# Attention in a two-layer block: head order, a PSUM copy and three small copies moved between engines

## The chip, the core and the metric

The kernel runs on one core of one Trainium2 chip. The core has TensorE (PE, matrix products), VectorE (DVE), ScalarE (ACT), GpSimd (POOL) and SyncE (SP), which issues the DMA transfers. Each engine works through its own queue in order, and semaphores tie the queues to each other. The metric is the device time of one execution in microseconds.

## The reference

Input is x of shape (8, 1024, 256), fp32. Four parts follow each other, each as x = x + part(layernorm(x)): an attention with 16 heads of 16 columns, an fp8-quantised linear layer, a Mamba block (convolution, selective scan, MLP) and a gated MLP. The diff touches the attention alone:

```python
q = (x @ Wq.T + bq); k = (x @ Wk.T + bk); v = (x @ Wv.T + bv)      # 16 heads of 16
scores = einsum('bihd,bjhd->bhij', q, k) / scale
logits = li[:, :, None, :] + lj[:, None, :, :] + rel_b             # 3 relations
relation_probs = softmax(logits, axis=-1)                          # per pair (i, j)
bias = einsum('bijk,hk->bhij', relation_probs, logical_bias)
gate = sigmoid(x @ gate_W.T + gate_b)
weights = softmax(scores + gate * bias, axis=-1)
out = einsum('bhij,bjhd->bihd', weights, v) @ Wo.T + bo
```

## The kernel before

The attention works on 64 tiles of 128 query rows, 8 per batch. While tile t runs through its 16 heads (step u = 0 to 15), the program also prepares the relation probabilities of tile t + 1, the value and gate rows of tile t + 8 and the query and key projections of tile t + 9, and finishes the output of the tiles before. Every engine has its own list of what it does at each u, written by hand in `body`; there is no planner. The first 9 blocks are projected ahead of the loop, and the tiles of the last batch prepare no later block (`pro` is false).

For each head, f builds the bias row in SBUF from the two relation tiles: srow = p1 * rho[h] + R0, where R0 and R1 are 128x1024 tiles in SBUF. `act_p` (L362) copies R1 into PSUM as `ps_p`, and VectorE's f (`dve_f`, L311) reads that copy and R0. On GpSimd, f (`pool_f`) is two instructions: L229 multiplies R1 by rho, L231 adds R0. `POOL_HEADS` says which heads GpSimd takes. Then s (`dve_s`, L322) adds the score row `ps_s` that TensorE made (L461), multiplies by the gate row `cur` and takes the row minimum; ScalarE's e (L390) makes the exponential, TensorE transposes it (L472), and ScalarE copies the transposed halves out (AT, L399). `ps_s` holds one head, so TensorE's score of head h + 1 waits for s of head h. `srow` has 8 buffers.

The relation probabilities of the next tile are made by a chain across the engines: rel (VectorE, L294 and L297, at u = 0 and 1), two differences (GpSimd, L204), three exponentials (ScalarE, L373 and L377), two sums (GpSimd, L209 and L212), y0 = Ln and Exp (ScalarE, L383 and L385), t (GpSimd, L216), y (VectorE, L302, at u = 11) and two products (GpSimd, L221), which give R0 and R1.

The projected queries and keys `qkf` (`dve_qk`, L268 and L270, at u = 15) are split into three bf16 parts by GpSimd during the next tile: hi (L190), rem (L192), mid (L196), lo (L198). SyncE writes the parts to DRAM (L523) and reads them back as Q of each tile (L540) and as K of a batch (L532, four groups of six loads), which is issued in the last tile of a batch. The load of x (L518) stands on the same queue. xn (L261) and stats (L253) on VectorE belong to the layernorm of the block that is prepared.

Of the kernel before, what the change touches and what calls it, by code (L numbers as in the profile page):

```python
# [18 lines left out]
NT = S // P  # L19
TILES = B * NT  # L20
DC = D // P
H = 16
# [24 lines left out]
def attention(nc, x_in, wqk, wvg, bqk, rows, ident_in, parts_d, x_out):  # L47
# [4 lines left out]

    AHEAD = NT + 1
    NROW = 8
    POOL_HEADS = (1, 4, 8, 12)
    DVE_HEADS = tuple(h for h in range(H) if h not in POOL_HEADS)
    NPH, NDH = len(POOL_HEADS), len(DVE_HEADS)
    LAG = 2
    TINY, HUGE = 1e-15, 1e15
    NAT = 2 * HG  # L60
    with ExitStack() as ctx:
# [123 lines left out]
            nc.gpsimd.tensor_tensor(rstd[:], ve[:], mhalf[:], ALU.pow).then_inc(rstd_ok, 1)  # L185

        def pool_rem(pool, p):
            alone(pool, parts_w, 16 * p + 16, pool_own)
            alone(pool, pm_free, 4 * p + 3 + 1, pool_own)
            nc.gpsimd.tensor_scalar(parts[:, 0], qkf[:], 1.0, 0.0, ALU.mult, ALU.add).then_inc(hi_ok, 1)  # L190
            alone(pool, hi_ok, p + 1, pool_own)
            nc.gpsimd.tensor_tensor(qkf[:], qkf[:], parts[:, 0], ALU.subtract).then_inc(rem_ok, 1)  # L192

        def pool_lo(pool, p):
            alone(pool, rem_ok, p + 1, pool_own)
            nc.gpsimd.tensor_scalar(parts[:, 1], qkf[:], 1.0, 0.0, ALU.mult, ALU.add).then_inc(mid_ok, 1)  # L196
            alone(pool, mid_ok, p + 1, pool_own)
            nc.gpsimd.tensor_tensor(parts[:, 2], qkf[:], parts[:, 1], ALU.subtract).then_inc(lo_ok, 1)  # L198

# [86 lines left out]
        def dve_rel(dve, t, k, step):  # L286

            d10, d20 = (Dj[:, i:i + 1, bass.ds(((t // NT) % 2) * S, S)].rearrange("p a s -> p (a s)") for i in range(2))
            a10, a20 = (cur[k][:, H + i:H + i + 1] for i in range(2))
            if step == 0:  # L290
                wait(dve, cur_ok, t + 1)
                wait(dve, p_ok, 2 * t)
                wait(dve, pm_free, 4 * (NT * (t // NT) + NT) - 1)
                nc.vector.tensor_scalar(RT[:], d10, a10, 0.0, ALU.add, ALU.max).then_inc(rel_step, 1)  # L294
            elif step == 1:
                dve.wait_ge(rel_step, 2 * t + 1)
                nc.vector.scalar_tensor_tensor(RT[:], d20, a20, RT[:], ALU.add, ALU.max).then_inc(rel_step, 1)  # L297
# [6 lines left out]
        def dve_f(dve, t, k, h):  # L304
            if h in POOL_HEADS:
                return
            r = rows_sb[h % NROW]
            if h == 0:
                wait(dve, pc_ok, t + 1)
            wait(dve, t_ok, 2 * (H * t + h) + 2)  # L310
            nc.vector.scalar_tensor_tensor(r[:], ps_p[:], rho[:, h:h + 1], R[k][0][:],  # L311
                                           ALU.mult, ALU.add).then_inc(fd_ok, 1)

        def dve_s(dve, t, k, h):
# [36 lines left out]
            act.wait_ge(eT_ok, p + 1)  # L351
            act.sem_inc(pm_free, 1)

        def act_cur(act, t, k):
            wait(act, kap_ok, t + 1)
            wait(act, a12_ok, t + 1)
            nc.scalar.copy(cur[k][:].unsqueeze(1), small[:, bass.ds(t % (2 * NT), 1), :]).then_inc(cur_ok, 1)

        def act_p(act, t, k):
            wait(act, p_ok, 2 * t + 2)  # L360
            wait(act, fd_ok, NDH * t)
            nc.scalar.copy(ps_p[:], R[k][1][:]).then_inc(pc_ok, 1)  # L362

        def act_gate(act, p, par, ib):
            wait(act, pm_free, 4 * p + 4 + 1)
# [279 lines left out]
        @block.gpsimd  # L645
        def _(pool):
            def project(pool, p, k, par, ib):
                front(pool, p)
                pool_ge(pool, p)
                pool_kappa(pool, p, par, ib)  # L650

            def front(pool, p):
                pool_rstd(pool, p)
                pool_gT(pool, p)
                pool_rem(pool, p)
                pool_lo(pool, p)

            def start(pool):
                front(pool, NT)
                pool_rel(pool, 0, 0, 0)  # L660
                pool_rel(pool, 0, 0, 1)
                pool_sum(pool, 0, 0, 0)
                pool_sum(pool, 0, 0, 1)
                pool_t(pool, 0)
                pool_p(pool, 0, 0, 0)
                pool_p(pool, 0, 0, 1)
                pool_f(pool, 0, 0, 1)

            def body(pool, t, k, par, ib, pro, post, look, before):
                pool_f(pool, t, k, 4)  # L670
                for n in range(2 * look):
                    pool_rel(pool, t + 1, 1 - k, n)
                if pro:
                    pool_rstd(pool, t + AHEAD)
                if followed(t, pro):
                    pool_rem(pool, t - 1 + AHEAD)
                pool_f(pool, t, k, 8)
                for n in range(2 * look):
                    pool_sum(pool, t + 1, 1 - k, n)
                if followed(t, pro):  # L680
                    pool_lo(pool, t - 1 + AHEAD)
                if post:
                    pool_xrb(pool, t - 1)
                pool_f(pool, t, k, 12)
                if pro:
                    pool_ge(pool, t + NT)
                if look:
                    pool_t(pool, t + 1)
                for n in range(2 * look):
                    pool_p(pool, t + 1, 1 - k, n)  # L690
                if pro:
                    pool_gT(pool, t + AHEAD)
                if look:
                    pool_f(pool, t + 1, 1 - k, 1)
                if pro:
                    pool_kappa(pool, t + NT, 1 - par, ib)

            def finish(pool):
                pool_xrb(pool, TILES - 1)

            nc.gpsimd.memset(mhalf[:], -0.5)
            for v in V:
                nc.gpsimd.memset(v[:, :, :, HD + 1:2 * HD], 0.0)
                nc.gpsimd.memset(v[:, :, :, HD:HD + 1], 1.0).then_inc(v_ok, 1)
            pool.wait_ge(v_ok, 2)
            run(pool, start, project, body, finish)

        @block.vector
        def _(dve):
# [17 lines left out]
            def body(dve, t, k, par, ib, pro, post, look, before):  # L727
                for u in range(H):
                    if u + 1 < H:
                        dve_f(dve, t, k, u + 1)  # L730
                    dve_s(dve, t, k, u)
                    if look and u < 2:
                        dve_rel(dve, t + 1, 1 - k, u)
# [13 lines left out]
                        dve_gate(dve, t + NT)  # L747
                    if pro and u == 15:
                        dve_qk(dve, t + AHEAD)
                    if look and u == 15:  # L750
                        dve_f(dve, t + 1, 1 - k, 0)

            def finish(dve):
                dve_out(dve, TILES - 2)
# [52 lines left out]
        def _(act):  # L807
            def front(act, p):
                act_xT(act, p)
                act_d(act, p)  # L810

            def project(act, p, k, par, ib):
                act_xT(act, p)
                act_d(act, p)
                act_gate(act, p, par, ib)

            def start(act):
                front(act, NT)
                for t in range(2):
                    act_cur(act, t, t)  # L820
                for step in range(3):
                    act_rel(act, 0, 0, step)
                act_y0(act, 0)
                act_p(act, 0, 0)

            def body(act, t, k, par, ib, pro, post, look, before):
                for u in range(H):
                    act_e(act, t, u)
                    if u >= LAG:
                        act_at(act, t, u - LAG)  # L830
                    elif post:
                        act_at(act, t - 1, H + u - LAG)
                    if u == 0 and (not isinstance(t, int) or t >= 2):
                        act_aT(act, t - 2)
                    if look and u in (1, 3, 4):
                        act_rel(act, t + 1, 1 - k, (1, 3, 4).index(u))
                    if post and u == 5:
                        act_o(act, t - 1)
                    if pro and u == 7:
                        act_gate(act, t + NT, 1 - par, ib)  # L840
                    if pro and u == 8:
                        act_xT(act, t + AHEAD)
                    if look and u == 8:
                        act_y0(act, t + 1)
                    if pro and u == 12:
                        act_d(act, t + AHEAD)
                    if look and u == 14:
                        act_p(act, t + 1, 1 - k)
                    if u == 15 and not (isinstance(t, int) and t >= TILES - 2):
                        act_cur(act, t + 2, k)  # L850

            def finish(act):
                for u in range(H - LAG, H):
# [10 lines left out]
        def _(pe):  # L864
# [26 lines left out]
            def body(pe, t, k, par, ib, pro, post, look, before):  # L891
# [5 lines left out]
                for u in range(H):  # L897
# [16 lines left out]
                        pe_xT(pe, p, om_next)  # L914
                    if pro and u == 9:
                        pe_d(pe, p, om_next)
                    if pro and u == 11:
                        pe_g(pe)
                    if pro and u in (13, 14):
                        pe_qk_proj(pe, p, om_next, u - 13)  # L920
                    if post and u == 15:
                        pe_aT(pe, o, 4 * p + 3 if pro else last_p)

# [1199 lines left out]
```

## Time and profile before

| | us |
|---|---|
| median of 3 runs | 6673.41 |
| lowest and highest | 6672.18, 6686.51 |
| profiled execution | 6672.18 |
| its span in the profile | 6670.4 |

The span by engine: TensorE is busy 84%, VectorE 72%, ScalarE 66%, GpSimd 56%. The first s runs at 212.7 us and the last at 3212.0 us, so the attention takes a little under half of the span. "Busy" is the time in which an instruction runs on the engine; an engine can pace a stage without being busy all of it.

### The profile page before, as it was taken

The numbers are of one execution on the slowest core, as the hardware profiler recorded it, in microseconds if no ns is written. First come the engines' busy times: TensorE is split into PE (matmuls) and PEld (weight loads), VectorE is DVE, ScalarE is ACT, GpSimd is POOL, SyncE is SP. The second block draws the span as 40 slices with busy tenths as digits, with TensorE's granted clock in tenths as the row PEclk, the third lists the DMA queues.
The fourth block names the chain that finished last, engine by engine and source line by source line (L and its number), as shares of the span: only waits on it lengthen the run. The fifth ranks groups of instructions, "written<-read, shape, count | busy, mean of one in ns | idle before, by whom it ended". The sixth has DMA issues, their size and how long they took to land. (4 is left out here: it accounts for less than half of the span.)

```text
span 6670.4 us, 125456 instructions
## 1 busy us (share of the span) xinstructions
PE 5589.2 (84%) x40354; PEld 3636.2 (55%) x40354; DVE 4778.9 (72%) x6130; ACT 4420.6 (66%) x7040; POOL 3752.2 (56%) x2177
## 2 busy tenths in 40 slices
PE   3688888888888888888535889989989988999999
PEld 3466656666666666655333444444444455666665
DVE  1788888888888888888776988888888882122121
ACT  0688888988888888899313878788787781111111
POOL 2777777877777777777222856766675581000000
PEclk7899999999999999999767999989999999999999
DMA  1212121111212111120122332232322222111110
GB/s 32 44 26 46 26 45 27 32 41 28 44 28 45 26 38 35 26 41 15 61 94 97 105 112 97 92 119 92 112 103 104 93 98 97 42 37 31 47 31 10
DMA packets 374673, 386.93 MB, mean 58 GB/s; under 512 B 223392, under 2 KB 300960, under 8 KB 374064
## 3 DMA queue, kind: packets, MB, share of 16 engines
q1 hardware_dynamic: 374064, 379.00, 19.7%
q8 instruction: 359, 5.88, 0.4%
q14 instruction: 250, 2.05, 0.1%
HBM read 293.58 MB, written 85.33 MB: 57 GB/s over the span
## 5 line engine op out<-in xcount | busy, mean ns | idle before, releaser
L322 DVE CUSTOM_DVE_ANT_0 srow<-srow,ps_s,cur 128x1024 f32<-128x1024 f32 x1024 | 1303.8, 1273 | 285.1 <-PE ps_s L461 196.1
L390 ACT ACTIVATE srow<-srow,nmax 128x1024 f32<-128x1024 f32 x1024 | 1184.7, 1157 | 271.3 <-DVE nmax L322 253.2
L399 ACT COPY AT<-ps_t 128x512 f32<-128x512 f32 x2048 | 1103.1, 594 | 83.6 <-PE ps_t L472 76.3
L1508 POOL TENSOR_TENSOR c_hc<-c_hs,c_cs 128x1024 f32<-128x1024 f32 x384 | 923.3, 2425 | 362.0 <-PE c_ps_y L1461 217.2
L472 PEld LDWEIGHTS ps_t<-ident,srow 128*128 128x128 f32 x8192 | 968.6, 143 | 263.5 <-ACT AT L399 63.6
L472 PE MATMUL ps_t<-ident,srow 128*128 128x128 f32 x8192 | 1099.4, 278 | 11.8 <-ACT AT L399 7.7
L1461 PE MATMUL c_ps_y<-c_hc,c_ident 128*128 128x512 f32 x2048 | 1006.4, 620 | 62.0 <-POOL c_hc L1508 61.4
L461 PE MATMUL ps_s<-K,Q 96*128 96x512 bf16 x2048 | 632.0, 391 | 479.8 <-DVE nmax L322 367.7
L311 DVE SCALAR_TENSOR_TENSOR srow<-ps_p,rho,R 128x1024 f32<-128x1024 f32 x768 | 975.0, 1270 | 13.7 <-ACT ps_p L362 9.2
L1772 DVE TENSOR_TENSOR_SCAN c_hs<-c_da,c_pd 128x1024 f32<-128x1024 f32 x384 | 868.2, 2279 | 149.3 <-PE c_pd L1447 125.8
L1558 ACT ACTIVATE c_sT<-c_room,c_bT 128x256 f32<-128x256 f32 x1536 | 647.8, 493 | 1.3
L231 POOL TENSOR_TENSOR srow<-srow,R 128x1024 f32<-128x1024 f32 x256 | 609.9, 2383 | 48.5 <-POOL srow L229 48.5
L484 PE MATMUL ps_o<-AT,V 128*32 128x128 f32 x16384 | 621.5, 282 | 1.1 <-issue 1.1
L1461 PEld LDWEIGHTS c_ps_y<-c_hc,c_ident 128*128 128x128 f32 x2048 | 367.1, 197 | 405.3 <-issue 288.3
L1447 PEld LDWEIGHTS c_pd<-c_ident,c_sT 128*128 128x128 f32 x3072 | 368.2, 146 | 318.8 <-issue 222.5
L1925 POOL TENSOR_TENSOR d_rstd<-d_ve,d_mhalf 128x4 f32<-128x4 f32 x16 | 16.3, 1019 | 898.8 <-DVE d_ve L957 898.8
L461 PEld LDWEIGHTS ps_s<-K,Q 96*128 96x128 bf16 x2048 | 132.9, 98 | 703.6 <-DVE nmax L322 579.0
L1500 POOL TENSOR_TENSOR c_db<-c_conv,c_bs 128x1024 f32<-128x1024 f32 x128 | 317.5, 2486 | 326.0 <-DMA c_bs<-bc_rows_d 225.2
L1549 ACT ACTIVATE c_da<-c_dt,c_a_neg 128x1024 f32<-128x1024 f32 x384 | 436.5, 1139 | 75.4 <-DVE c_hs L1772 75.1
L1447 PE MATMUL c_pd<-c_ident,c_sT 128*128 128x128 f32 x3072 | 421.4, 282 | 76.6 <-ACT c_sT L1558 61.1
L484 PEld LDWEIGHTS ps_o<-AT,V 128*32 128x32 f32 x16384 | 409.1, 111 | 136.9 <-issue 133.4
L204 POOL TENSOR_TENSOR R<-Dj,RT 128x1024 f32<-128x1024 f32 x128 | 300.9, 2372 | 311.5 <-DVE RT L297 311.5
(200 smaller groups left out, 8588.8 us busy)
## 6 DMA issues: line engine op xcount, KB each, us to landing
c_cs<-bc_rows_d SPq DMA_DIRECT2D x256, 512.0 KB, 3.8
c_bs<-bc_rows_d SPq DMA_DIRECT2D x64, 512.0 KB, 4.7
parts_d<-parts SPq DMA_DIRECT2D x65, 384.0 KB, 3.3
K<-parts_d SPq DMA_DIRECT2D x192, 128.0 KB, 4.5
Q<-parts_d SPq DMA_DIRECT2D x384, 64.0 KB, 2.9
ym_d<-c_conv SPq DMA_DIRECT2D x32, 512.0 KB, 2.7
d_ym<-ym_d SPq DMA_DIRECT2D x16, 1024.0 KB, 7.2
xt<-in_x SPq DMA_DIRECT2D x65, 128.0 KB, 3.3
```

Of the source, the lines that this page charges most:

```text
L311: nc.vector.scalar_tensor_tensor(r[:], ps_p[:], rho[:, h:h + 1], R[k][0][:], ALU.mult, ALU.add).then_inc(fd_ok, 1)
L322: nc.vector.tensor_tensor_reduce(r[:], r[:], ps_s[:], cur[k][:, h:h + 1], BIG, ALU.add, ALU.min, nmax[:, h % NROW:h % NROW + 1]).then_inc( ...
L390: nc.scalar.activation(r[:], r[:], ACT.Exp, scale=-1.0, bias=nmax[:, h % NROW:h % NROW + 1]).then_inc(e_ok, 1)
L399: nc.scalar.copy(AT[h % NAT][:, HG * half:HG * half + HG, :], ps_t[:, half]).then_inc(at_ok, 1)
L461: last = nc.tensor.matmul(ps_s[:, n * 512:(n + 1) * 512], Q6[k][:, h, :], K6[:, h, n * 512:(n + 1) * 512], start=True, stop=True)
L472: last = nc.tensor.transpose(ps_t[:, half, i, :], rows_sb[h % NROW][:, j * P:(j + 1) * P], ident[:])
L484: last = nc.tensor.matmul(ps_o[32 * i:32 * i + 32, j, :], V[par][:, n, h, :], AT[h % NAT][:, n, :], start=(n == 0), stop=(n == NT - 1))
L1447: last = nc.tensor.transpose(pd[:, c, k * P:(k + 1) * P], src[:, k, c * P:(c + 1) * P], ident[:])
L1461: last = nc.tensor.matmul(ps_y[:, c, cut], ident[:], hc[(2 * n + c) % RING][:, cut], start=n == 0, stop=n == NS - 1)
L1508: nc.gpsimd.tensor_tensor(hc[(2 * n + c) % RING][:], hs[(2 * ROWS_T.index(n) + c) % NHS][:], cs[n % RING][:], ALU.mult).then_inc(hp_ok, 1)
L1558: last = nc.scalar.activation(sT[i % NSC][:, k, :], dtxT[:, k, pair * PD:(pair + 1) * PD], ACT.Copy, scale=bT[:, k, n:n + 1])
L1772: nc.vector.tensor_tensor_scan(hs[j % NHS][:], da[c][:], pd[:, c, :], 0.0, ALU.mult, ALU.add).then_inc(h_ok, 1)
```

## The change

Heads: `POOL_HEADS` goes from (1, 4, 8, 12) to (4, 8, 12, 15). VectorE's f of head 0 of the next tile moves ahead of s of head 15, and f of heads 0 and 1 reads R1 in SBUF instead of `ps_p` (`FROM_PSUM = 2`); the copy into PSUM moves from ScalarE's u = 14 to u = 15. The copy of `cur` moves from ScalarE to VectorE, ahead of rel's first step. hi and mid move from GpSimd to ScalarE (`act_hi`, `act_mid`, at u = 0 and 3), rem moves ahead of GpSimd's differences and lo ahead of its f of head 8. ScalarE's exponentials go from u = 1, 3, 4 to 1, 4, 5, y0 from 8 to 9, `act_d` from 12 to 11. On TensorE `pe_g` goes from 11 to 10, and the two halves of the projection from 13, 14 to 12, 13.

```diff
-    POOL_HEADS = (1, 4, 8, 12)
+    POOL_HEADS = (4, 8, 12, 15)
+    FROM_PSUM = 2
...
         def pool_rem(pool, p):
-            alone(pool, parts_w, 16 * p + 16, pool_own)
-            alone(pool, pm_free, 4 * p + 3 + 1, pool_own)
-            nc.gpsimd.tensor_scalar(parts[:, 0], qkf[:], 1.0, 0.0, ALU.mult, ALU.add).then_inc(hi_ok, 1)
             alone(pool, hi_ok, p + 1, pool_own)
...
         def pool_lo(pool, p):
-            alone(pool, rem_ok, p + 1, pool_own)
-            nc.gpsimd.tensor_scalar(parts[:, 1], qkf[:], 1.0, 0.0, ALU.mult, ALU.add).then_inc(mid_ok, 1)
             alone(pool, mid_ok, p + 1, pool_own)
...
             if step == 0:
-                wait(dve, cur_ok, t + 1)
+                wait(dve, kap_ok, t + 1)
+                wait(dve, a12_ok, t + 1)
                 wait(dve, p_ok, 2 * t)
+                wait(dve, s_ok, H * (t - 1))
+                nc.vector.tensor_scalar(cur[k][:].unsqueeze(1), small[:, bass.ds(t % (2 * NT), 1), :],
+                                        1.0, None, ALU.mult).then_inc(cur_ok, 1)
+                dve.wait_ge(cur_ok, t + 1)
...
             if h == 0:
+                wait(dve, p_ok, 2 * t + 2)
+            elif h == FROM_PSUM:
                 wait(dve, pc_ok, t + 1)
+            p1 = R[k][1] if h < FROM_PSUM else ps_p
...
-            nc.vector.scalar_tensor_tensor(r[:], ps_p[:], rho[:, h:h + 1], R[k][0][:],
+            nc.vector.scalar_tensor_tensor(r[:], p1[:], rho[:, h:h + 1], R[k][0][:],
...
+        def act_hi(act, p):
+            wait(act, parts_w, 16 * p + 16)
+            wait(act, pm_free, 4 * p + 3 + 1)
+            nc.scalar.copy(parts[:, 0], qkf[:]).then_inc(hi_ok, 1)
+
+        def act_mid(act, p):
+            wait(act, rem_ok, p + 1)
+            nc.scalar.copy(parts[:, 1], qkf[:]).then_inc(mid_ok, 1)
...
-                pool_f(pool, 0, 0, 1)
...
                 pool_f(pool, t, k, 4)
+                if followed(t, pro):
+                    pool_rem(pool, t - 1 + AHEAD)
...
                 if followed(t, pro):
-                    pool_rem(pool, t - 1 + AHEAD)
+                    pool_lo(pool, t - 1 + AHEAD)
                 pool_f(pool, t, k, 8)
...
-                if followed(t, pro):
-                    pool_lo(pool, t - 1 + AHEAD)
...
-                if look:
-                    pool_f(pool, t + 1, 1 - k, 1)
+                pool_f(pool, t, k, 15)
...
                     if u + 1 < H:
                         dve_f(dve, t, k, u + 1)
+                    elif look:
+                        dve_f(dve, t + 1, 1 - k, 0)
                     dve_s(dve, t, k, u)
...
-                    if look and u == 15:
-                        dve_f(dve, t + 1, 1 - k, 0)
...
+                    if followed(t, pro) and u == 0:
+                        act_hi(act, t - 1 + AHEAD)
...
-                    if look and u in (1, 3, 4):
-                        act_rel(act, t + 1, 1 - k, (1, 3, 4).index(u))
+                    if look and u in (1, 4, 5):
+                        act_rel(act, t + 1, 1 - k, (1, 4, 5).index(u))
+                    if followed(t, pro) and u == 3:
+                        act_mid(act, t - 1 + AHEAD)
...
-                    if look and u == 8:
+                    if look and u == 9:
                         act_y0(act, t + 1)
-                    if pro and u == 12:
+                    if pro and u == 11:
                         act_d(act, t + AHEAD)
-                    if look and u == 14:
+                    if look and u == 15:
                         act_p(act, t + 1, 1 - k)
-                    if u == 15 and not (isinstance(t, int) and t >= TILES - 2):
-                        act_cur(act, t + 2, k)
...
-                    if pro and u == 11:
+                    if pro and u == 10:
                         pe_g(pe)
-                    if pro and u in (13, 14):
-                        pe_qk_proj(pe, p, om_next, u - 13)
+                    if pro and u in (12, 13):
+                        pe_qk_proj(pe, p, om_next, u - 12)
```

## Rows read from the trace of the kernel before

**Rows 1.** Stages: stretch, length, busy time (instructions) by engine, clock, DMA.
```profile
core 0: us, PE busy (x) PEld busy (x) DVE busy (x) ACT busy (x) POOL busy (x), PEclk, DMA share, GB/s
183.00:2873.00 2690.00, 2260.88 (x25852) 1647.10 (x25852) 2322.76 (x3362) 2336.71 (x3526) 2079.02 (x1354) 0.97 0.17 35
```

**Rows 2.** Timeline of VectorE, one tile: start, duration, engine, line, what [idle before].
```profile
1019.26 1.28 DVE L322 CUSTOM_DVE_ANT_0 srow<-srow,ps_s,cur 128x1024 f32<-128x1024 f32 x1 [0.28 <-DVE srow L311]
...
1020.47 0.88 DVE L294 TENSOR_SCALAR RT<-Dj,cur 128x1024 f32 x1
...
1034.70 1.60 DVE L261 TENSOR_SCALAR xn<-xt,mv,rstd 128x256 f32<-128x256 f32 x1
...
1044.96 1.27 DVE L322 CUSTOM_DVE_ANT_0 srow<-srow,ps_s,cur 128x1024 f32<-128x1024 f32 x1
...
1051.27 1.22 DVE L302 SCALAR_TENSOR_TENSOR R<-RT,R 128x1024 f32<-128x1024 f32 x1
...
1057.36 1.19 DVE L311 SCALAR_TENSOR_TENSOR srow<-ps_p,rho,R 128x1024 f32<-128x1024 f32 x1
1058.46 1.27 DVE L322 CUSTOM_DVE_ANT_0 srow<-srow,ps_s,cur 128x1024 f32<-128x1024 f32 x1
...
1061.10 1.28 DVE L322 CUSTOM_DVE_ANT_0 srow<-srow,ps_s,cur 128x1024 f32<-128x1024 f32 x1 [1.35 <-PE ps_s L461]
...
1062.71 0.61 DVE L268 SCALAR_TENSOR_TENSOR qkf<-ps_m,b_qk,eT 128x128 f32<-128x128 f32 x2 [0.33 <-PE ps_m L427]
...
1063.57 1.27 DVE L311 SCALAR_TENSOR_TENSOR srow<-ps_p,rho,R 128x1024 f32<-128x1024 f32 x1
1065.13 1.28 DVE L322 CUSTOM_DVE_ANT_0 srow<-srow,ps_s,cur 128x1024 f32<-128x1024 f32 x1 [0.29 <-DVE srow L311]
```

**Rows 3.** Timeline of ScalarE around y0 of the same tile.
```profile
1046.21 1.08 ACT L383 ACTIVATE R<-RT 128x1024 f32<-128x1024 f32 x1
1047.32 1.06 ACT L385 ACTIVATE R<-R 128x1024 f32<-128x1024 f32 x1
1048.29 1.13 ACT L390 ACTIVATE srow<-srow,nmax 128x1024 f32<-128x1024 f32 x1
1049.33 1.05 ACT L399 COPY AT<-ps_t 128x512 f32<-128x512 f32 x2
```

**Rows 4.** Timeline of GpSimd in the same tile.
```profile
1038.71 2.37 POOL L212 TENSOR_TENSOR RT<-RT,R 128x1024 f32<-128x1024 f32 x1 [0.18 <-POOL RT L209]
...
1048.56 2.38 POOL L216 TENSOR_TENSOR RT<-RT,R 128x1024 f32<-128x1024 f32 x1 [0.92 <-ACT R L385]
1052.67 4.72 POOL L221 TENSOR_TENSOR R<-R,R 128x1024 f32<-128x1024 f32 x2 [1.73 <-DVE R L302]
1058.09 1.07 POOL L235 TENSOR_SCALAR eT<-eT 128x256 f32<-128x256 f32 x1 [0.71 <-ACT eT L348]
1059.14 1.12 POOL L229 TENSOR_SCALAR srow<-R,rho 128x1024 f32<-128x1024 f32 x1
1060.45 2.39 POOL L231 TENSOR_TENSOR srow<-srow,R 128x1024 f32<-128x1024 f32 x1 [0.18 <-POOL srow L229]
```

**Rows 5.** Waits of the stretch 183 to 3215: total, times, longest.
```profile
DVE stats L253 <- DMA xt<-in_x: 48.1, 6, 9.3
```

**Rows 6.** Timeline of VectorE and GpSimd in tile 0; the instructions of L1719 (ns).
```profile
216.99 2.30 DVE L297 SCALAR_TENSOR_TENSOR RT<-Dj,cur,RT 128x1024 f32<-128x1024 f32 x1
215.86 2.36 POOL L231 TENSOR_TENSOR srow<-srow,R 128x1024 f32<-128x1024 f32 x1 [0.18 <-POOL srow L229]
L1719 DVE TENSOR_TENSOR c_conv<-c_conv,c_sz x32: 1198/1218/3372, 3834.1 to 5511.6; 128x1024 f32<-128x1024 f32 x32
```

**Rows 7.** Timelines of SyncE's queue and VectorE at the first batch boundary.
```profile
559.39 0.40 SPq L523 DMA_DIRECT2D parts_d<-parts  x1
562.80 27.31 SPq L532 DMA_DIRECT2D K<-parts_d  x24
590.72 0.36 SPq L518 DMA_DIRECT2D xt<-in_x  x1
597.39 0.43 DVE L253 BATCH_NORM_STATS2 stats<-xt 128x6 f32<-128x256 f32 x1 [7.93 <-DMA xt<-in_x]
```

**Rows 8.** Timeline of VectorE in a tile of the last batch.
```profile
3043.42 1.28 DVE L311 SCALAR_TENSOR_TENSOR srow<-ps_p,rho,R 128x1024 f32<-128x1024 f32 x1 [1.13 <-PE ps_t L472]
```

More of the change, by code:

```diff
@@ L352, in act_d @@
             act.sem_inc(pm_free, 1)
[L354 to L357, printed above, removed]
         def act_p(act, t, k):
@@ L810, in front @@
                 act_d(act, p)
+                act_hi(act, p)
+                act_mid(act, p)
             def project(act, p, k, par, ib):
@@ L814, in project @@
                 act_d(act, p)
+                act_hi(act, p)
                 act_gate(act, p, par, ib)
+                act_mid(act, p)
             def start(act):
                 front(act, NT)
-                for t in range(2):
-                    act_cur(act, t, t)
                 for step in range(3):
```

## The prediction
> **What bounds the kernel now.** I read the windows by stage first. The attention stage is the stretch that the diff touches, and in its main part all engines are fairly busy: VectorE 2323 us and ScalarE 2337 us of 2690, GpSimd 2079 [rows 1]. Busy shares do not say which engine paces, so next comes VectorE's timeline of one steady tile [rows 2]. It runs the 16 steps almost without a gap: one f (bias row, 1.20 us from start to start) and one s (score row, 1.20 us) per head. The gaps stand where an s has no f ahead of it. The score buffer in PSUM is single, so TensorE starts the next score only after the last s; s of head 15 waited 1.35 us that way. The same happens ahead of the GpSimd heads 4, 8 and 12. From s(0) at 1019.26 to the next s(0) at 1065.13 a tile takes 45.87 us. VectorE is the pacing engine: what I have to find is how long each tile is on VectorE's own line.
>
> The second thing to see is how narrow the side chain is that makes the next tile's probabilities: rel (VectorE), two differences (GpSimd), three exponentials (ScalarE), two sums (GpSimd), y0 (ScalarE, Ln and Exp), t (GpSimd), y (VectorE), two products p (GpSimd). In the rows, y0 ended at 1048.38, t ran 1048.56 to 1050.94 and y started at 1051.27 [rows 2 to 4]. The slack ahead of y is 0.33 us. The third is the wait at batch boundaries: VectorE's stats waited for the load of x, 48.1 us in 6 tiles [rows 5].
>
> **The change, part by part.** Times below count from s(0) of a tile = 0; y stood at 32.0, and y to the next s(0) was 1065.13 - 1051.27 = 13.86.
>
> *y0 goes from ScalarE's step 8 to step 9.* Now e(9) (exponential of head 9) and its two AT copies come first. The chain after s(9) is: s(9) ends at 1044.96 + 1.20 = 1046.16; e(9) takes 1.04 and the copies 0.96 to the next start; y0 1.11 + 1.06; hand-over 0.18; t 2.38 [rows 2 to 4]. With about 0.1 to reach ScalarE that is 6.9 us. VectorE needs only 1051.27 - 1046.16 = 5.1 us from there to y. So y waits at least 1.8 us, on every tile. ScalarE also carries two more copies (hi and mid, 128x512; the nearest rows are its copies of that size at about 0.5 to 0.6 us) and its exponentials stand one step later, so it arrives some 0.7 us late; nothing takes that back before y. I take 2.5 us beyond the moment at which VectorE is free; bounds 1.8 and 3.
>
> *Head 15 goes to GpSimd, head 1 to VectorE, and f(0) of the next tile comes before s(15).* The number of f on VectorE stays 12. f(0) would cover the 1.35 us ahead of s(15), and the 0.29 us between f(0) and s(0) goes [rows 2]; the gap ahead of s(14) is new and of like size (1061.10 - 1058.46 = 2.64 from s to s). But GpSimd's f(15) stands behind its two products: from y, 1.40 to their start, 4.72 for both, 1.07 for eT, 1.12 + 0.18 + 2.39 for f(15) [rows 4]. It ends at y + 10.9. VectorE's own line reaches the place of s(15) at y + 4.7 + 2.6 + 1.2 + 1.2 = y + 9.8. That alone costs 1.1 us.
>
> *f(0) and f(1) read R from SBUF instead of the copy in PSUM.* The copy goes one step later on ScalarE and is needed only from head 2; that part is free. The price is elsewhere: both tensors of f(0) and f(1) are now in SBUF. Every f of before has one in PSUM, and none of them grew beside GpSimd work (1.27 us each). Two instructions that read two SBUF tensors show what happens [rows 6]: rel's second step started at 216.99 inside a GpSimd operation of 215.86 to 218.22 and took 2.30 us, that is, it ended 1.07 after GpSimd did; the product of L1719, 1.22 us at the median, took up to 3.37. So such an instruction ends about 1.08 us after the GpSimd one it meets. f(0) comes at y + 8.6 and f(15)'s addition runs y + 8.5 to 10.9: f(0) ends at y + 11.95, s(15) at 13.15, qkf (0.85 without its wait of 0.33) at 14.0. If f(0) gets in first, the addition is late by as much and s(15) starts at the same moment. Then f(1) starts at y + 14.0. GpSimd has meanwhile begun f(4): its first half after f(0) ends, about 12.1 to 13.2, its addition 13.4 to 15.8. f(1) ends at 15.8 + 1.08 = y + 16.9, and there s(0) starts. Before it was 13.86: +3.05 per tile. With no lock at all f(1) would end at y + 14.2, so +0.35; these are the bounds.
>
> The Trainium skill (SBUF — State Buffer, Who interferes with whom) says that VectorE with two SBUF inputs and a GpSimd instruction that reads SBUF exclude each other for the whole instruction. By that rule the term is the same 3.05, and the rows agree, with 2.30 us in place of 1.27; without both it would be 0.35.
>
> *cur moves from ScalarE to VectorE, with a wait on itself:* about 0.22 us, as from one small instruction to the next; rel's first step meets no GpSimd work any more and goes from 0.88 to 0.75. Together +0.15; below zero it can't go, above it is 0.4. GpSimd is idle then, so nothing holds it.
>
> *hi and mid move from GpSimd to ScalarE, rem and lo earlier.* rem now runs at about 4.2 to 5.3, where rel's second step (4.55) wants two SBUF inputs: +0.65, bounds 0 and 1.1. The xn instruction took 1.60 us in place of about 0.45 because f(8)'s addition ran beside it [rows 2]. In the new order I get xn at 16.3 and that addition at 16.45: it slips in ahead, -1.1. This is close; met, it would cost up to +1.3 instead.
>
> *lo earlier and the batch boundary.* The parts are written at 559.39, the 24 K loads run for 27.3 us from 562.80, in four groups one behind the other, x is issued at 590.72 behind them on SP's queue, and stats waited until 597.39, 7.93 us [rows 7]. lo leaves its place behind f(8) and two sums, so it comes 3.7 + 4.9 = 8.6 us earlier, and the tile gets longer besides. The wait vanishes: -48 over the run; bounds 0 and -52. The last K group needs the scores of head 15: a quarter of the 27.3 us and 6.7 us from x's issue to stats make 13.5 us, and I count about 15 us from that score to stats (qkf, f(1), the locks, then three s and three f of the next tile), so x is still in time, narrowly.
>
> **The sum.** To y: 32.0 + 0.15 + 0.65 - 1.1 = 31.7, plus the wait 2.5 = 34.2; plus 16.9 = 51.15 us per tile, against 45.87: +5.3. For the 56 tiles that prepare a later one: 56 x 5.3 = +297. Boundaries: -48. In the last 7 look-ahead tiles there is no xn, rem or eT: y sits hard on the chain already and gets y0's 2.4 us; behind y, f(0) waited 1.13 us for the PSUM copy [rows 8], which is gone, against the locks: 0, or +2.4 if f(1) meets the addition. I take 7 x 2.4 = +17. The first nine blocks of projections: hi and mid go at about the same length on another engine, +-3. Total +266. The profiled execution took 6672.2 us (span 6670.4), 1.2 below the median of the runs. 6672 + 266 = 6938, rounded to **6930 us**.
>
> **Rivals.**
> *No locks in the way* (f(0), f(1) and rel's second step fall into GpSimd's gaps, or two SBUF inputs cost nothing here). For it: GpSimd's order leaves gaps of 0.18 us and the evidence of the lock within attention is one tile. Against: the same pattern in L1719. VectorE would be ready for y at 31.05, y would start at 33.55 (+1.55), and behind it come +0.35: +1.9 per tile; 106 - 48 + 17 = +75, so 6747.
> *xn meets the addition of f(8)*. For it: before, it met in nearly every tile. The loss of 2.4 is partly taken from the wait at y: +1.5 per tile, 50 tiles, +75: 7013.
> *Faster: the K loads decide.* If the tile on VectorE's line costs less than 48 / 56 = 0.86 us more, the earlier lo wins. That needs y not to wait, as when ScalarE runs ahead of VectorE at step 9, and f(15) to be in time. At a tile of the old length: 6672 - 48 = 6624. Against it: the 6.9 us after s(9) all depend on each other, with 5.1 us of cover.
> *The copies don't leave the path*: mid reaches GpSimd so late that lo, f(8) and the sums wait; the second sum ended at 1041.08 and y0 began at 1046.21 [rows 3, 4], so 5 us are free for this, and it adds nothing up to there.
>
> **Numbers.** A measurement here tells about 0.2%, 13 us. Forecast as worked out, 6860 to 7000: 0.60. No locks, 6710 to 6790: 0.12. Between these two: 0.06. xn met, over 7000: 0.08 (half of it within 7030). Faster: 0.10. Within 0.2%: 0.04. So faster 0.10, same 0.04, slower 0.86. The range 6710 to 7030 holds about 0.82; the likeliest case's own is 6860 to 7000.
>
> **What would show it.** y with idle time ahead of it, released by GpSimd's t, on nearly every tile, about 2.5 us. The f with R as source far above 1.27 us in the mean, 2.5 to 3 us, those with ps_p unchanged. s(15) following f(0) at once. rel's second step near 1.9. xn near 0.45. Stats without a wait for x. A tile of 51 us. I am wrong if y does not wait, if f from SBUF stays at 1.28, or if ScalarE, longer by two copies, turns out to pace the tile.

## The result and the profile after

| | us |
|---|---|
| median after, 4 runs (lowest, highest) | 6914.8 (6910.8, 6922.6) |
| median before, 4 runs on the same chip | 6679.8 |
| ratio after / before, 95% interval | 1.0354 [1.0336, 1.0371] |
| span of the profiled execution, after | 6918.5 |
| predicted | 6930, range 6710 to 7030 |

The change made the kernel 3.5% slower, 15 us from the forecast. The span grew by 248.1 us, and nearly all of it lies where the prediction put it. The first s of the attention starts at 210.4 us (212.7 before), that of tile 56 at 3079.1 (2872.8), the last one at 3452.0 (3212.0): +208.6 in the 56 tiles that prepare a later one, +33.7 in the last batch, -2.4 ahead of them, +8 behind.

The windows of the two stages of the kernel after answer to [rows 1]; the columns are the same.

```profile
183.00:3079.00 2896.00, 2350.98 (x25842) 1718.68 (x25846) 2419.31 (x3416) 2402.32 (x3581) 2078.17 (x1240) 0.93 0.16 33
3079.00:3455.00 376.00, 292.46 (x3423) 205.95 (x3416) 311.61 (x403) 320.92 (x446) 240.51 (x122) 0.95 0.08 17
```

VectorE is busy 97 us longer in the main part, which lasts 206 us longer: about half of the loss is VectorE's own instructions taking longer, the other half is waiting. The clock fell from 0.97 to 0.93. Now one tile, in VectorE's timeline after; it answers to [rows 2].

```profile
1076.11 1.27 DVE L326 CUSTOM_DVE_ANT_0 srow<-srow,ps_s,cur 128x1024 f32<-128x1024 f32 x1
1077.31 0.16 DVE L291 TENSOR_SCALAR cur<-small 128x18 f32 x1
1077.85 0.75 DVE L295 TENSOR_SCALAR RT<-Dj,cur 128x1024 f32 x1 [0.38 <-DVE cur L291]
...
1080.91 1.96 DVE L298 SCALAR_TENSOR_TENSOR RT<-Dj,cur,RT 128x1024 f32<-128x1024 f32 x1
...
1092.63 0.41 DVE L257 TENSOR_SCALAR xn<-xt,mv,rstd 128x256 f32<-128x256 f32 x1
...
1110.39 1.23 DVE L303 SCALAR_TENSOR_TENSOR R<-RT,R 128x1024 f32<-128x1024 f32 x1 [1.74 <-POOL RT L212]
...
1118.05 1.28 DVE L326 CUSTOM_DVE_ANT_0 srow<-srow,ps_s,cur 128x1024 f32<-128x1024 f32 x1 [1.48 <-PE ps_s L469]
1119.26 3.03 DVE L315 SCALAR_TENSOR_TENSOR srow<-R,rho,R 128x1024 f32<-128x1024 f32 x1
1122.21 1.27 DVE L326 CUSTOM_DVE_ANT_0 srow<-srow,ps_s,cur 128x1024 f32<-128x1024 f32 x1
1123.41 0.60 DVE L264 SCALAR_TENSOR_TENSOR qkf<-ps_m,b_qk,eT 128x128 f32<-128x128 f32 x2
1124.26 2.88 DVE L315 SCALAR_TENSOR_TENSOR srow<-R,rho,R 128x1024 f32<-128x1024 f32 x1
1127.07 1.27 DVE L326 CUSTOM_DVE_ANT_0 srow<-srow,ps_s,cur 128x1024 f32<-128x1024 f32 x1
```

The tile lasts 50.96 us (forecast 51.15). y stands at 34.28 behind 1.74 us of waiting for t; from y to the next s(0) it is 16.68, where it was 13.86. The two instructions that read R from SBUF take 3.03 and 2.88. GpSimd's timeline of the same tile says why:

```profile
1111.79 4.70 POOL L217 TENSOR_TENSOR R<-R,R 128x1024 f32<-128x1024 f32 x2 [1.44 <-DVE R L303]
1118.82 2.38 POOL L227 TENSOR_TENSOR srow<-srow,R 128x1024 f32<-128x1024 f32 x1 [0.18 <-POOL srow L225]
1123.65 2.41 POOL L227 TENSOR_TENSOR srow<-srow,R 128x1024 f32<-128x1024 f32 x1 [0.18 <-POOL srow L225]
```

The addition of f(15) runs 1118.82 to 1121.20, and f(0) ends at 1122.29, 1.09 after it. The addition of f(4) ends at 1126.06, and f(1) ends at 1127.14, 1.08 after it. Both VectorE instructions started while such an addition ran, and both ended about 1.08 us behind it, as in [rows 6]. Below, "lock" stands for this: of two instructions on VectorE and GpSimd, the later one is held until the earlier one is done.

The waits of the attention, after (us in total, times, longest), answer to [rows 5]:

```profile
DVE R L303 <- POOL RT L212: 130.2, 64, 16.6
DVE RT L295 <- DVE cur L291: 19.3, 51, 0.4
```

The wait at y comes on all 64 tiles, 1.8 us each beside the first (16.6). Before, it was 19.4 us in 3 cases. The wait of stats for x is gone. SyncE's queue at the first boundary, after, beside [rows 7]:

```profile
580.65 0.39 SPq L531 DMA_DIRECT2D parts_d<-parts  x1
584.16 30.37 SPq L540 DMA_DIRECT2D K<-parts_d  x24
615.14 0.36 SPq L526 DMA_DIRECT2D xt<-in_x  x1
```

x is still issued behind the K loads, 34.5 us behind the write of the parts (31.3 before). What moved is where the parts stand in the tile: 34.0 us ahead of the next s(0), at 614.66, where it was 22.0 (559.39 against 581.41). So x is issued right at that s(0), and stats comes in time.

One tile doesn't show that there are two kinds of tile. The profile's line of f from SBUF has a median of 1558 ns, not 2900, and that of the copy of cur is split as well (min, median, max in ns, after):

```profile
L315 DVE SCALAR_TENSOR_TENSOR srow<-R,rho,R x128: 1273/1558/3031, 207.1 to 3413.8; 128x1024 f32<-128x1024 f32 x128
L291 DVE TENSOR_SCALAR cur<-small x64: 164/647/1165, 181.3 to 3369.1; 128x18 f32 x58, 128x18 f32<-128x18 f32 x6
```

Of the 56 tiles that prepare a later block, 29 have f(0) at 3.0 us, f(1) at 2.9 and the copy of cur at 0.17. In the other 27 f(0) takes 1.3 to 1.6 and f(1) 1.3 to 1.4, and the copy of cur takes 1.15 in 25 of them. Here is one of these 27 in VectorE's timeline, then in GpSimd's; behind them stand the windows of the same tile during and after TensorE's idle stretch (columns as in [rows 1]):

```profile
1171.13 1.28 DVE L326 CUSTOM_DVE_ANT_0 srow<-srow,ps_s,cur 128x1024 f32<-128x1024 f32 x1 [3.09 <-PE ps_s L469]
1172.33 1.41 DVE L315 SCALAR_TENSOR_TENSOR srow<-R,rho,R 128x1024 f32<-128x1024 f32 x1
...
1176.16 1.28 DVE L315 SCALAR_TENSOR_TENSOR srow<-R,rho,R 128x1024 f32<-128x1024 f32 x1
...
1178.55 1.15 DVE L291 TENSOR_SCALAR cur<-small 128x18 f32 x1
```

```profile
1170.28 2.38 POOL L227 TENSOR_TENSOR srow<-srow,R 128x1024 f32<-128x1024 f32 x1 [0.18 <-POOL srow L225]
...
1176.30 3.35 POOL L227 TENSOR_TENSOR srow<-srow,R 128x1024 f32<-128x1024 f32 x1 [0.18 <-POOL srow L225]
```

```profile
1163.00:1165.00 2.00, 0.00 (x0) 0.00 (x0) 2.00 (x3) 1.07 (x4) 1.73 (x1) 1.00 0.00 0
1167.00:1169.00 2.00, 2.00 (x28) 1.61 (x28) 1.04 (x3) 1.78 (x3) 2.00 (x3) 0.53 0.00 0
```

TensorE had nothing to do for 2.77 us, up to 3.7 us behind the start of y, because the wait at y had made s(12) late. Behind that its granted clock is 0.53, near the lower of its two levels (1.2 of 2.4 GHz). Its work ahead of s(14) takes longer, s(14) waits 3.09 us, and when f(0) comes, f(15)'s addition is almost over: it ends at 1172.66, and f(0) 1.08 later. f(1) then gets in first, the addition of f(4) is held (3.35 us in place of 2.38) to 1179.65, and the copy of cur, 18 columns wide, ends at 1179.70. From y to the next s(0) such tiles take 15.3 to 17.8 us, with a median of 4.6 from s(0) to s(1) against 3.6 in the 29. A stretch of low clock starts between 2 and 6.5 us behind y in all 27 of them and in none of the 29. The slow clock takes the lock's place and costs about as much.

### The profile page after: what moved, and what is told of

Same layout as the page of the kernel before. It is cut to its first block and busy times, and to the rows that moved or that the text cites. A ratio compares the mean times of both kernels' runs of the same rounds, so it can differ in the third digit from the quotient of the medians.

```text
span 6918.5 us, 125391 instructions
## 1 busy us (share of the span) xinstructions
PE 5697.9 (82%) x40354; PEld 3722.8 (54%) x40354; DVE 4890.5 (71%) x6194; ACT 4500.0 (65%) x7106; POOL 3751.5 (54%) x2047
## 5 line engine op out<-in xcount | busy, mean ns | idle before, releaser
L480 PE MATMUL ps_t<-ident,srow 128*128 128x128 f32 x8192 | 1135.9, 284 | 17.6 <-ACT AT L407 16.3
L480 PEld LDWEIGHTS ps_t<-ident,srow 128*128 128x128 f32 x8192 | 999.6, 146 | 278.1 <-ACT AT L407 68.2
L315 DVE SCALAR_TENSOR_TENSOR srow<-ps_p,rho,R 128x1024 f32<-128x1024 f32 x640 | 817.9, 1278 | 0.6 <-ACT ps_p L361 0.6
L227 POOL TENSOR_TENSOR srow<-srow,R 128x1024 f32<-128x1024 f32 x256 | 643.4, 2513 | 47.0 <-POOL srow L225 47.0
L492 PE MATMUL ps_o<-AT,V 128*32 128x128 f32 x16384 | 658.5, 294 | 0.3
L492 PEld LDWEIGHTS ps_o<-AT,V 128*32 128x32 f32 x16384 | 431.5, 115 | 148.8 <-issue 143.9
```

The source lines that it names most:

```text
L315: nc.vector.scalar_tensor_tensor(r[:], p1[:], rho[:, h:h + 1], R[k][0][:], ALU.mult, ALU.add).then_inc(fd_ok, 1)
L480: last = nc.tensor.transpose(ps_t[:, half, i, :], rows_sb[h % NROW][:, j * P:(j + 1) * P], ident[:])
L492: last = nc.tensor.matmul(ps_o[32 * i:32 * i + 32, j, :], V[par][:, n, h, :], AT[h % NAT][:, n, :], start=(n == 0), stop=(n == NT - 1))
```

## The experiments

All ratios are against the kernel before, whose medians beside these runs were 6676.8 to 6682.1. "u" counts the heads of a tile.

**y0 back to step 8**, the rest of the change kept.

```diff
-                    if look and u == 9:
+                    if look and u == 8:
                         act_y0(...)
```

> The changed kernel with y0 back at ScalarE's step 8; the rest stays. My theory (y waits because e(9) and its copies now stand ahead of y0): the 1.8 to 2.1 us per tile come back on 63 tiles, 115 to 135 us less, so about 6790; the idle time ahead of y falls from 130 us in all to under 30. Rival (ScalarE is too full with two more copies and paces the tile whatever their order): the time stays within 30 us of 6915 and the wait moves to another place.

Measured: 6810.2, ratio 1.0191 [1.0171, 1.0210], 105 us below after. The wait at y falls from 130.2 us to 20.7, and the median tile from 51.10 to 49.23. The gain is 1.87 a tile, close to the 1.74 of wait in the timeline. It is 10 us short of the range expected, and it is not the rival's under 30: ScalarE is not what paces the tile.

**y0 late in the kernel before**, the same line edited the other way.

```diff
-                    if look and u == 8:
+                    if look and u == 9:
```

> The kernel before with one edit: y0 at ScalarE's step 9 in place of 8. My theory: the chain of 6.9 us from s(9) to y against 5.1 of cover gives 1.8 us per tile, 2.4 in the last batch; 115 to 125 us more, so about 6800. Rival (ScalarE catches up and slack takes it): under 30 us more.

Measured: 6804.9, ratio 1.0184 [1.0167, 1.0201], so +125. Its wait, with the same columns:

```profile
DVE R L302 <- POOL RT L216: 130.4, 64, 18.7
```

The one line costs 125 us without the rest of the change and 105 with it, and the wait is the same to 0.2 us.

**f(0) and f(1) from the PSUM copy**, the rest of the change kept.

```diff
-    FROM_PSUM = 2
+    FROM_PSUM = 0
...
-                    if look and u == 15:
+                    if look and u == 13:
                         act_p(...)
```

> The changed kernel, but f(0) and f(1) read the copy in PSUM, which ScalarE makes at step 13; the rest stays. My theory (two SBUF inputs meet GpSimd's additions): all f take 1.28 us, f(0) may wait about 1 us for the copy, the stretch from y to the next s(0) falls from 16.7 to about 14.2, the small cur copy meets nothing and takes 0.17; some 2.5 us per tile, 140 to 170 us less, so 6745 to 6775. Rival (the stretch behind y is set by TensorE's new order and by GpSimd's f of head 15, not by the lock): under 50 us less, and s(15) waits for its f instead.

Measured: 6890.0, ratio 1.0313 [1.0289, 1.0336], 25 us below after, where at least 140 was expected. Every f now takes 1.28:

```profile
L313 DVE SCALAR_TENSOR_TENSOR srow<-ps_p,rho,R x768: 1264/1278/1285, 210.1 to 3418.7; 128x1024 f32<-128x1024 f32 x192
```

So the lock is gone and most of the time is not. From y to s(0), 14 of the 56 tiles take 14.5 us, 33 take 16.0 to 16.1 and 9 take 17.3 to 17.7. TensorE's timeline in a tile of the first kind and in a slow one, in this kernel:

```profile
1105.03 0.60 PE L467 MATMUL ps_s<-K,Q 96*128 96x512 bf16 x2 [2.77 <-DVE nmax L324]
...
1106.45 0.86 PE L490 MATMUL ps_o<-AT,V 128*32 128x128 f32 x24
1107.24 1.16 PE L433 MATMUL ps_m<-xnT,w_qk 128*128 128x128 f32 x8
...
1204.62 0.61 PE L467 MATMUL ps_s<-K,Q 96*128 96x512 bf16 x2 [2.76 <-DVE nmax L324]
...
1206.21 1.51 PE L490 MATMUL ps_o<-AT,V 128*32 128x128 f32 x24
```

Both come behind an idle stretch of 2.8 us. In the second the 24 output products take 1.51 in place of 0.86, and a window there (1206 to 1208) has a granted clock of 0.50. A stretch of low clock starts between 2 and 6.5 us behind y in 41 of the 42 slow tiles and in none of the 14 fast ones. The rival that named TensorE's new order had the size right.

Two other runs show what it takes. With y0 back as well (below, both back) there is no such stretch in any tile, so in this kernel the wait at y costs twice: once for itself, once by what it does to TensorE's clock. But in the kernel before with y0 late, which has the same wait, only 5 of the 56 tiles have one. TensorE's idle stretch at the same place is shorter there:

```profile
1082.97 0.61 PE L461 MATMUL ps_s<-K,Q 96*128 96x512 bf16 x2 [1.68 <-DVE nmax L322]
```

With both back, where y doesn't wait, TensorE is idle there for about 1.0 us; in the kernel before, no gap near y is over 0.9. So other edits of the change add the remaining microsecond. The likely one is TensorE's new order, which has a product (`pe_g`) done a head earlier; no run tried it by itself.

**The projections a head earlier**, in the kernel of the last experiment: TensorE's products of q and k for the block ahead go into the idle stretch behind y.

```diff
-                    if pro and u in (12, 13):
-                        pe_qk_proj(pe, p, om_next, u - 12)
+                    if pro and u in (11, 12):
+                        pe_qk_proj(pe, p, om_next, u - 11)
```

> The changed kernel with f(0) and f(1) from PSUM (6890 us), and with TensorE's two halves of the query and key projection one step earlier, at 11 and 12. In that kernel about half of the tiles take 16.1 us from y to s(0), the others 14.5; in the slow ones TensorE has the lower clock behind its 2.8 us of idle time and the projection ahead of the score of head 14 takes 1.9 us. Theory: the projection moves into the idle time, s(14) comes 1.2 to 2.8 us after s(13) sooner, all tiles take 14.5 or less; 50 to 80 us less, 6810 to 6840. Rival (the slow tiles have another cause, a late transpose or copy): within 15 us of 6890.

Measured: 6813.0, ratio 1.0203 [1.0186, 1.0220], 77 us below the last one. 49 of the 56 tiles now take 14.4 to 14.5 from y to s(0). The clock still falls about as often, 75 stretches in the attention against 77, but elsewhere: a low stretch starts between 2 and 6.5 us behind y in 5 tiles (41 before this edit) and between 11 and 16.5 us behind it in 46 (none). The edit takes both the fall and the eight products out of the time ahead of s(14); how much each of the two gives, the run doesn't tell.

**The same edit in the kernel after.**

```diff
-                    if pro and u in (12, 13):
+                    if pro and u in (11, 12):
```

> The changed kernel with TensorE's two projection halves one step earlier, at 11 and 12; f(0) and f(1) still read SBUF. With f(0) and f(1) in PSUM this edit gave 77 us. Theory: here s(15) is tied to GpSimd's f(15) and to the lock, not to TensorE, so the lower clock costs nothing on top: under 30 us less, 6885 to 6915. Rival (the clock's cost adds to the lock's): 60 us less or more.

Measured: 6909.8, ratio 1.0359 [1.0340, 1.0378], 5 us below after, less than the scatter of its own runs (6889 to 6930). Now 47 of the 56 tiles have both locks, in place of 29, and the other 9 have one. This is the clearest of the runs on how the two effects cover each other: take the late TensorE away and the lock is met more often, at the same price.

**Both back**: y0 at step 8 and f(0), f(1) from PSUM, the rest of the change kept.

```diff
-    FROM_PSUM = 2
+    FROM_PSUM = 0
...
-                    if look and u == 9:
+                    if look and u == 8:
                         act_y0(...)
...
-                    if look and u == 15:
+                    if look and u == 13:
                         act_p(...)
```

> The changed kernel with both edits undone: y0 at ScalarE's step 8, and f(0) and f(1) from the PSUM copy made at step 13. What is left is the new head order, cur on VectorE, hi and mid on ScalarE and the early lo. My theory (the wait at y and the lock are the loss, the early lo a gain of about 60): a tile of 46.5 to 47, against 45.9, so 6650 to 6700, level with before. Rival (the rest of the change costs by itself, through a fuller ScalarE): above 6750.

Measured: 6690.3, ratio 1.0016 [1.0004, 1.0027], 225 us below after. The two edits take away all but some 11 us of the slowdown. Alone they gave 105 and 25, so they don't add: each one alone leaves the other's cost in place, and low stretches of the clock with it (73 and 77 in the attention; with both back 23, as before).

The 11 us are a net figure. This kernel still has lo early, which gives 66 us by itself (below), and it is 76 us slower than the kernel before with lo early alone: at the median 14.52 us from y to s(0) against 13.86, and 3.62 from s(0) to s(1) against 3.22. The copy of cur, below, accounts for part of that; the rest was not taken apart.

**The head part alone** in the kernel before: head 15 to GpSimd, f(0) ahead of s(15), f(0) and f(1) from SBUF.

```diff
-    POOL_HEADS = (1, 4, 8, 12)
+    POOL_HEADS = (4, 8, 12, 15)
...
+    FROM_PSUM = 2
...
+            p1 = R[k][1] if h < FROM_PSUM else ps_p
...
-                    if look and u == 14:
+                    if look and u == 15:
                         act_p(...)
```

> The kernel before with the head part alone: GpSimd takes heads 4, 8, 12 and 15, f(0) stands ahead of s(15), f(0) and f(1) read R1 in SBUF, the PSUM copy at step 15. y0, cur, hi, mid, lo and TensorE's order stay. My theory (f from SBUF ends 1.08 us after the GpSimd work it meets): the stretch from y to the next s(0) goes from 13.9 to about 17, no wait at y; 160 to 200 us more, 6840 to 6880. Rival (the lock costs little when nothing else is moved): within 60 us of before.

Measured: 6837.1, ratio 1.0224 [1.0196, 1.0251], +155. Here the lock also goes the other way. VectorE's timeline of this kernel, then GpSimd's:

```profile
1103.96 2.00 DVE L315 SCALAR_TENSOR_TENSOR srow<-R,rho,R 128x1024 f32<-128x1024 f32 x1
1108.46 1.28 DVE L326 CUSTOM_DVE_ANT_0 srow<-srow,ps_s,cur 128x1024 f32<-128x1024 f32 x1 [2.50 <-POOL srow L232]
```

```profile
1103.78 1.12 POOL L230 TENSOR_SCALAR srow<-R,rho 128x1024 f32<-128x1024 f32 x1
1105.08 3.11 POOL L232 TENSOR_TENSOR srow<-srow,R 128x1024 f32<-128x1024 f32 x1 [0.18 <-POOL srow L230]
```

f(0) started 0.18 us into GpSimd's multiplication and ended 1.06 us behind it, at 1105.96. The addition was then held until f(0) was done and took 3.11, and s(15) waited 2.50 us for it. Either way y to s(0) is about 17 us (17.14 in the median).

**cur back on ScalarE**, in the kernel after: the copy and its wait leave VectorE, and ScalarE makes it behind the exponential of head 15.

```diff
-                nc.vector.tensor_scalar(cur[k][:].unsqueeze(1), small[...], 1.0, None, ALU.mult).then_inc(cur_ok, 1)
-                dve.wait_ge(cur_ok, t + 1)
...
+                    if u == 15 and not (...):
+                        act_cur(act, t + 2, k)
```

> The changed kernel with the copy of cur back on ScalarE, behind e(15). It prices the copy on VectorE, forecast at 0.15 us per tile. In the profile it has a median of 0.65, up to 1.17, and the wait for itself of 0.38. Theory: 0.5 to 1.2 us per tile come back, part of it lost again because rel then meets GpSimd's addition itself: 20 to 60 us less, 6855 to 6895. Rival (the copy costs the forecast 0.15): 10 us less.

Measured: 6881.2, ratio 1.0308 [1.0290, 1.0325], 34 us below after; the forecast had +0.15 a tile for this move, some 9 us. s(0) to s(1) falls from 3.61 to 3.06 in the tiles with both locks, and from 4.59 to 3.99 in the others. In these others rel's first step now meets f(4)'s addition in the copy's place:

```profile
L290 DVE TENSOR_SCALAR RT<-Dj,cur x64: 741/1662/1735, 186.2 to 3326.1; 128x1024 f32 x51, 128x1024 f32<-128x1024 f32 x13
```

**lo early alone** in the kernel before.

```diff
                 if followed(t, pro):
                     pool_rem(pool, t - 1 + AHEAD)
+                    pool_lo(pool, t - 1 + AHEAD)
                 pool_f(pool, t, k, 8)
...
-                if followed(t, pro):
-                    pool_lo(pool, t - 1 + AHEAD)
```

> The kernel before with one edit: GpSimd does lo right behind rem, ahead of its f of head 8, all on GpSimd. My theory (K loads chain behind lo): VectorE's wait for x, 48 us, goes, and xn meets a shorter piece of GpSimd work; 48 to 100 us less, so 6580 to 6632. Rival (the K loads are held by the scores of the last tile, not by lo): x still comes late, under 15 us less. Other rival: f(8) and the sums come 1.9 us later and make y wait, up to 1.5 us per tile, no gain.

Measured: 6614.2, ratio 0.9905 [0.9888, 0.9921], 66 us faster than before. The waits of stats for x are 2.8 us in all (48.1 before), and xn fell from 1576 to 1194 ns at the median, with GpSimd's order around it changed. This is the good part of the change, and no version found was faster.

**Three attempts to get more out of it**, each with the edits of the one ahead kept. The first puts f(0), from PSUM, ahead of s(15), with its copy at step 12; the second moves cur's copy on ScalarE right behind the exponential of head 15; the third moves xn a head earlier.

```diff
+                    elif look:
+                        dve_f(dve, t + 1, 1 - k, 0)
...
-                    if look and u == 14:
+                    if look and u == 12:
                         act_p(...)
```

> A version meant to beat both: the kernel before, lo right behind rem (6614 us), and f(0) of the next tile ahead of s(15), reading PSUM, with the copy at ScalarE's step 12 so that it is there in time. Heads, y0, cur and TensorE stay. If VectorE's line behind y is what counts, f(0) fills the 1.35 us ahead of s(15) and the 0.3 ahead of s(0) goes: 1.2 to 1.6 us per tile, 75 to 100 less, 6515 to 6540. If the copy at step 12 holds ScalarE up, which has to wait about 0.5 us for the last f, the exponentials come late and it gives under 30.

```diff
                     act_e(act, t, u)
+                    if u == 15 and not (...):
+                        act_cur(act, t + 2, k)
```

> Second try at a faster version: early lo, f(0) ahead of s(15) and the PSUM copy at step 12 as in the last try (6618 us), and ScalarE copies cur right behind e(15) instead of behind the two AT copies. In that try y to s(0) fell by 1.0 us per tile, but s(0) to s(1) rose by 1.0, with rel waiting 0.85 us for cur. Theory: this wait goes, 0.8 us per tile, 45 to 60 us less, 6560 to 6575. Rival (rel then meets GpSimd's addition of f(4) instead): under 20 less.

```diff
-                    if pro and u == 5:
+                    if pro and u == 4:
                         dve_xn(dve, t + AHEAD, 1 - k)
```

> As the run above, and xn one step earlier on VectorE (step 4), where GpSimd is in a short operation instead of f(8)'s addition. xn took 1.2 us where it takes 0.41 alone. Theory: 0.5 to 0.8 us per tile, 25 to 45 us less than the run above. Rival (rstd from GpSimd is not there yet): no gain.

Measured: 6617.8, 0.9904 [0.9887, 0.9921]; 6617.7, 0.9915 [0.9899, 0.9932]; 6629.0, 0.9931 [0.9915, 0.9948]. None beats the simple version, and none gives what was expected of it. In the first, y to s(0) is 1.0 us shorter and s(0) to s(1) 1.0 us longer. The second shows where that comes from. rel's first step has one source in SBUF and writes to SBUF; it now comes early enough to meet the addition of f(4):

```profile
1046.70 1.92 DVE L294 TENSOR_SCALAR RT<-Dj,cur 128x1024 f32 x1
```

```profile
1045.66 2.41 POOL L231 TENSOR_TENSOR srow<-srow,R 128x1024 f32<-128x1024 f32 x1 [0.18 <-POOL srow L229]
```

It ended 0.55 us behind the addition, and its median went from 971 to 1912 ns. In the first, rel's first step had waited 0.85 us for cur instead. A microsecond won ahead of s(0) was given back behind it, in the second by the same lock on another instruction. In the third, xn stood at 411 ns at the median, but it was at 472 already in the second, so little was left to win; why the third is 11 us slower is open.

## Why the prediction was right

The direction, the place and the main mechanisms were right; the closeness of the total is in part luck, as a term 40 us too high and one 17 us too low partly cancelled, beside some 6 us outside both. One step of the prediction, the one on cur, failed.

*The wait at y* (forecast 2.5 us, bounds 1.8 and 3). Right in kind, too high in size: 1.74 in the steady tile, 1.87 less in the median tile when it is removed, 105 to 125 us over the run. The terms that I listed for the chain behind s(9) add up to 6.83 us, not 6.9, and 6.83 less the cover of 5.11 is 1.72: the chain alone gives the wait. The delay of 0.7 us that I added for ScalarE's two more copies did not reach y.

*From y to s(0)* (forecast 16.9). Right where it was worked out: 16.66 in the median, f(0) and f(1) at 3.03 and 2.88 with the predicted 1.08 us behind the addition. It holds in 29 of the 56 tiles. In the other 27 TensorE's clock had fallen behind the wait at y, s(14) came late, and f(0) and f(1) were held little or not at all. The rival without locks (6747) fell all the same: in these 27, s(14) and then cur's copy are late instead. With the head part alone the stretch went from 13.86 to 17.14, +3.28 where I had +3.05.

The Trainium skill (SBUF — State Buffer, Who interferes with whom) adds that order of issue decides which side blocks. This case's traces agree, with 3.03 us for VectorE behind GpSimd and 3.11 us for GpSimd behind VectorE.

*cur* (forecast +0.15, at most 0.4) is the step that failed, in two ways. The first is its sentence that GpSimd is idle then, so that nothing holds the copy. In the 25 tiles where f(1) gets in ahead of f(4)'s addition, that addition is pushed to just that place, and the copy takes 1.15 us. The second is its size where nothing holds it: from the copy's start to rel's it is 0.54 us (1077.31 to 1077.85), 0.38 of it a wait for the copy itself, where I had 0.22. s(0) to s(1) grew from 3.21 to 3.62 in the median and from 3.68 to 4.14 in the mean over the 56 tiles. Moving the copy back took 0.55 us off that stretch in the tiles with both locks and gave 34 us in all, where I had about 9. I had priced the moved instruction by the neighbours it has in the old order.

*rel's second step* (forecast +0.65, near 1.9). 1.96 in the tile shown above, but 1.28 at the median: it takes over 1.5 us in 21 of its 64 cases. *xn* (forecast -1.1): 410 ns at the median against 1576, right.

*The boundary* (forecast -48). Right and rather low: the wait is gone, and in the kernel before lo early alone gives 66.

*The sum.* I had +297 - 48 = +249 for the 56 tiles, and they gave +208.6. The steady tile was right at 51.0, but I took the difference from a tile of 45.87, while the mean over all 56 before is 47.5. With the boundaries in it, the mean tile grew 3.7, where the forecast comes to 4.4. What the longer tiles of before spent their time on, and why the new waits did not come on top, was not worked out. *The last batch* (forecast +17) gave +33.7, the term of the sum most wrong in proportion. y's wait is 2.3 us in each of the 7 tiles, as forecast. What is missing is cur again: its copy meets f(4)'s addition in every one of them (1.15 us), with s(0) to s(1) going from 3.15 to 4.2 in the mean; another microsecond a tile or so, between s(1) and y, stays open. These two misses had opposite signs.

*Not foreseen at all*: TensorE's clock. Moving the projections a head earlier gives nothing clear in the kernel after (5 us), since the locks then take over, but 77 us once these are gone. The other stages, +8, were left unexplained.

## What to carry to other kernels

When an instruction moves, price it by the neighbours it will have in the new order on all engines, as the copy of cur shows. When two costs sit one behind the other in the same stretch, undo both as well as each: 105 and 25 apart were 225 together. A change that bundles several edits deserves to be taken apart before it is dropped: one of its lines, lo early, was worth 66 us.

## What the runs showed of the hardware

- A VectorE instruction with both sources in SBUF (128 x 1024, f32) that starts inside a GpSimd instruction of this kernel ends 1.06 to 1.09 us behind it (3.03, 2.88, 2.00 and 1.41 us in place of 1.27). Once it has started, it holds GpSimd's in turn (3.11 and 3.35 us in place of 2.38).
- Instructions with one source are not free of this. rel's first step took 1.92 us in place of 0.75, and a copy of 18 columns 1.15 us in place of 0.17. The Trainium skill (VectorE: DVE Perf Modes, What auto-detection actually checks) says that an instruction with a single source takes a mode that uses both read ports when source and destination are in SBUF and their outermost dimensions above one are both even, or equal. The traces agree as far as they go, with these two. f from PSUM, with one of its two sources in SBUF, took 1.26 to 1.29 us in all 768 cases.
- A wait of VectorE on its own preceding instruction cost 0.38 us (cur, 51 times, 19.3 us in all).
- Behind idle stretches of TensorE of nearly the same length, 2.76 and 2.77 us, the granted clock was 0.50 in one tile and 1.00 in another. What tells them apart was not tried. Such low stretches in the attention: 23 before, 82 after, 23 with both edits back. The wait at y is not their only cause: with y0 back alone there are 73, of which 33 start 11 to 16.5 us behind y, where the locks are.
